# Normalizing the attention output: a K=2 fp32 matmul broadcast in PSUM and VectorE in place of a broadcast DMA and GpSimd

## The chip, the cores and the metric

One Trainium2 chip, all 8 NeuronCores. Each core works on 4 of the 32 sequences of the batch, with no exchange between cores. The metric is the device time of the slowest core, in microseconds (us). Lower is better.

## The reference, cut to what matters

Layer-normed input `xn`, causal attention with 16 heads of 64, a gated feed-forward on weights and activations that are quantized to FP4 and back, and the residual: `x + attn(xn) + ffn(xn)`. For the change only this part counts:

```python
scores = jnp.einsum('bhqd,bhkd->bhqk', Q, K) / math.sqrt(d_k)
scores = jnp.where(causal, scores, -jnp.inf)
probs = jax.nn.softmax(scores, axis=-1)          # exp(scores) / Z, Z = row sum
attn = jnp.einsum('bhqk,bhkv->bhqv', probs, V)
return jnp.einsum('bhsv,hdv->bsd', attn, WO)     # output projection
```

The kernel computes `exp` without the division, sums up numerator and Z, and divides the attention output by Z afterwards: it multiplies by 1/Z. This multiplication is what the change rewrites.

## The kernel before

The program is written by hand, engine by engine: `P.emit(engine, instruction, waits, inc)` appends an instruction with its semaphore waits to the engine's own list, and each engine runs its list in order. First all weights are cast or quantized and stored to HBM. Then each of the 4 sequences of a core (loop over `b`) goes through the same stages, with a barrier over all engines at its start and another before the feed-forward:

1. Layer norm, quantization, transposes and V projection for 16 row tiles (L443 to L527), then Q and K projections (L534 to L558).
2. Attention (L570 to L634): 16 heads, each with 4 chunks of 512 queries. TensorE makes scores (L582, contraction over 64 rows), ScalarE exponentiates (L594), GpSimd masks (L601), TensorE multiplies by V with a column of ones (L608, 65 output rows in `ps_c`), so that row 64 is Z. VectorE casts 64 rows into `atnt` (L619), bf16, heads 2p and 2p+1 in the partitions 0 to 63 and 64 to 127 of slice p. ScalarE copies Z out (L625), and SyncE stores it to HBM, `rz_d` (L631).
3. Normalization: SyncE issues the loads of the output weights (L638) and of the gate and up weights (L643, L645: 5632 KB each), then that of all Z (L649). VectorE takes the reciprocal (L653) and SyncE stores it back (L656). For each head pair p of 8, two DMAs (L666, L671) read one row of 8 KB each from HBM 64 times, into 64 partitions, so that a tile of 128x2048 f32 holds 1/Z of the two heads. GpSimd multiplies `atnt[:, p, :]` by it in place (L676, 128x2048). Two such tiles alternate (`RZBC`, `RZBC2`); the DMA for p+2 waits for the multiplication of p.
4. Output projection (L688 to L715): 16 row tiles t, each 8 slices p by 2 halves of 512 columns, into `ps_a` (L700). For t = 0 the two matmuls of slice p wait for the multiplication of slice p. ScalarE copies `ps_a` out (L708), and SyncE stores it (L712). There is one `ps_a`, so the matmuls of t+1 wait for the copy of t.
5. Barrier, then feed-forward (from L739), which uses all engines.

Of the kernel before, what the change touches and what calls it, by code (L numbers as in the profile page):

```python
# [9 lines left out]
ALU = mybir.AluOpType  # L10
# [47 lines left out]
def build_core_program(nc, S=2048, NB=4, QC=None):  # L58
# [21 lines left out]
    rz_d = nc.dram_tensor("rz_d", [H, S], F32, kind="Internal").ap()  # L80
# [9 lines left out]
    with es:  # L90
# [94 lines left out]
        ps_c = es.enter_context(nc.psum_tensor("ps_c", [128, 1024], F32))  # L185
# [3 lines left out]
        s_w = Sem(es, nc, "s_w")  # L189
# [91 lines left out]
        for win, wout in ((wqt_in, wq_d), (wkt_in, wk_d), (wvt_in, wv_d), (wot_in, wo_d)):  # L281
            for c in range(NCD):
# [36 lines left out]
        for win, wout in ((wg_in, wg_d), (wu_in, wu_d)):  # L319
            for ic in range(NI):  # L320
# [4 lines left out]
                    out=stg, in_=win[ic * 128:(ic + 1) * 128, :]),  # L325
                    waits=[(s_w, s_w.n), (s_ve, stg_rd[wp])], inc=(s_w, 16))
# [33 lines left out]
        for c in range(NCD):  # L360
# [4 lines left out]
                out=stg, in_=wd_in[c * 128:(c + 1) * 128, :]),  # L365
                waits=[(s_w, s_w.n), (s_ve, stg_rd[wp])], inc=(s_w, 16))
# [8 lines left out]
        for b in range(NB):  # L375
# [68 lines left out]
            for t in range(NT):  # L444
# [11 lines left out]
                    waits=[(s_ve, ve_st)], inc=(s_ac, 1))  # L456
# [4 lines left out]
                    waits=[(s_pe, xnb_rd)], inc=(s_ac, 1))  # L461
# [12 lines left out]
                if t >= 1:  # L474
                    pxnq, pt = pending_xnq
                    for c in range(NCD):
# [3 lines left out]
                            waits=([(s_ve, pending_ve), (s_ac, s_ac.n)] if c == 0 else []),  # L480
                            inc=((s_pe, 1) if c == NCD - 1 else None))
# [4 lines left out]
                        waits=[(s_pe, s_pe.n)], inc=(s_ac, 1))  # L486
# [3 lines left out]
                for c in range(NCD):  # L490
                    P.emit("tensor", lambda e, xnb=xnb, c=c: e.transpose(
                        ps_t[:, c * 128:(c + 1) * 128], xnb[:, c * 128:(c + 1) * 128], idn[:]),
                        waits=([(s_ac, s_ac.n), (s_po, po_const)] if c == 0 else []),
                        inc=((s_pe, 1) if c == NCD - 1 else None))
# [4 lines left out]
                    waits=[(s_pe, s_pe.n)], inc=(s_ac, 1))  # L499
                ac_xnt_t = s_ac.n  # L500
                for c in range(NCD):
                    for ci, (ca, cb) in enumerate(bank_chunks(0, D)):
# [4 lines left out]
                            start=(c == 0), stop=(c == NCD - 1)),  # L507
                            waits=([(s_ac, ac_xnt_t), (s_w, w_attn_ld)]
                                   if (c == 0 and ci == 0) else []),
# [24 lines left out]
            for widx, dst in enumerate((qt_sb, kt_sb)):  # L534
                if widx == 1:
                    P.emit("sync", lambda e, wa_sb=wa_sb: e.dma_start(
                        out=wa_sb, in_=wk_d[:]),
# [119 lines left out]
                out=rz_d.rearrange("h (a c) -> (h a) c", a=8), in_=zbuf[:, :]),  # L657
                   waits=[(s_ve, ve_rz)], inc=(s_ws, 16))
            ws_rz = s_ws.n
            po_norm_prev = 0  # L660
            po_norm_p = []
            po_hist = [0, 0]
            for p in range(NP):
                rzbc = vf(RZBC if p % 2 == 0 else RZBC2, S)
                ssem = s_sc if p % 2 == 0 else s_sc2
                P.emit("sync", lambda e, p=p, rzbc=rzbc: e.dma_start(  # L666
                    out=rzbc[0:64, :],
                    in_=rz_d[2 * p:2 * p + 1, :].broadcast_to([64, S])),
                    waits=[(s_ws, ws_rz)] + ([(s_po, po_hist[p % 2])] if po_hist[p % 2] else []),
                    inc=(ssem, 16))  # L670
                P.emit("sync", lambda e, p=p, rzbc=rzbc: e.dma_start(  # L671
                    out=rzbc[64:128, :],
                    in_=rz_d[2 * p + 1:2 * p + 2, :].broadcast_to([64, S])),
                    inc=(ssem, 16))
                sc_rz = (ssem, ssem.n)
                P.emit("gpsimd", lambda e, p=p, atnt=atnt, rzbc=rzbc: e.tensor_tensor(  # L676
                    atnt[:, p, :], atnt[:, p, :], rzbc, op=ALU.mult),
                    waits=[sc_rz, (s_ve, ve_rz), (s_po, s_po.n)],
                    inc=(s_po, 1))
                po_norm_prev = s_po.n  # L680
                po_hist[p % 2] = s_po.n
                po_norm_p.append(s_po.n)
            po_norm = s_po.n

            ws_ot_last = 0
            evac_a = max(pvreader4[0], pvreader4[1])
            for t in range(NT):  # L688
                for p in range(NP):
                    for ci, (ca, cb) in enumerate(bank_chunks(0, D)):  # L690
                        w0 = []
                        if ci == 0:
                            if t == 0:
                                w0 = [(s_po, po_norm_p[p]), (s_w, w_wo_ld)]
                                if p == 0:
                                    w0.append((s_ac, evac_a))
                            elif p == 0:
                                w0 = [(s_ac, evac_a)]
                        P.emit("tensor", lambda e, t=t, p=p, ca=ca, cb=cb, atnt=atnt,
                               wo_sb=wo_sb: e.matmul(  # L700
                            ps_a[:, ca:cb], atnt[:, p, t * 128:(t + 1) * 128],
                            wo_sb[:, p, ca:cb],
                            start=(p == 0), stop=(p == NP - 1)),
                            waits=w0,
                            inc=((s_pe, 1) if (p == NP - 1 and cb == D) else None))
                pe_op = s_pe.n
                ot = vf(OT0 if t % 2 == 0 else OT1, D)
                P.emit("scalar", lambda e, ot=ot: e.copy(ot, ps_a[:]),  # L708
                       waits=[(s_pe, pe_op)] + ([(s_ws, ws_ot_last)] if (t >= 2 and ws_ot_last) else []),
                       inc=(s_ac, 1))  # L710
                evac_a = s_ac.n
                P.emit("sync", lambda e, ot=ot, b=b, t=t: e.dma_start(  # L712
                    out=attn_scr[b * S + t * 128: b * S + (t + 1) * 128, :], in_=ot),
                    waits=[(s_ac, s_ac.n)], inc=(s_ws, 16))
                ws_ot_last = s_ws.n  # L715
# [191 lines left out]
```

How the kernel before makes its waits and increments, by code:

```python
        def run(e, fn=fn, ws=ws, k_inc=k_inc):  # L37
            for h, v in ws:
                e.wait_ge(h, v)
            inst = fn(e)
            if k_inc is not None:
                inst.then_inc(*k_inc)
# [8 lines left out]
        def run(e, ws=ws):  # L51
            for h, v in ws:
                e.wait_ge(h, v)
```

## Time and profile before

| | us |
|---|---|
| median of 2 runs | 8965.6 (8931.3 to 9000.0) |
| the profiled execution | 8982.05 |
| its span, slowest core (core 7) | 8980.5 |
| spans of the 8 cores | 8902.4 to 8980.5 |
| TensorE busy | 5759.1 (64%) |
| VectorE busy | 3092.9 (34%) |
| ScalarE busy | 2404.7 (27%) |
| GpSimd busy | 2394.4 (27%) |

Busy time is a sum over stages with different limits, so it does not tell what one stage is worth. The barriers cut the span into stages that don't overlap. A stage's length is read from the timeline, and what ends last in it from the chain of work. The granted clock of TensorE is given as a share of its full speed: 0.50 is 1.2 GHz, 1.00 is 2.4 GHz.

### The profile page before, as it was taken

Reading aid. Unit: us, or ns where it says so; the run is one execution under the profiler, and the core shown is the slowest. Engines: PE = TensorE matmul, PEld = TensorE weight load, DVE = VectorE, ACT = ScalarE, POOL = GpSimd, SP = SyncE. Lnnn points to the kernel's source line nnn. Section 1 sums busy time; section 2 is a strip of 40 time slices with the busy share of each in tenths; the row PEclk is TensorE's granted clock in tenths of the full one; section 3 lists DMA queues with packets and bytes.
Section 4 is the critical chain, followed back from the end, with each engine's and each line's share of the span. In section 5 each row is a group of like instructions: output and inputs, shape, how many; then the busy total and the mean of one; then the engine's idle time right before and its main releaser. Section 6 shows DMA issues by size and latency. Waiting matters only on the chain.

```text
span 8980.5 us, 80926 instructions; the slowest of 8 cores (8902.4 to 8980.5 us)
## 1 busy us (share of the span) xinstructions
PE 5759.1 (64%) x21136; PEld 2253.1 (25%) x21136; DVE 3092.9 (34%) x5204; ACT 2404.7 (27%) x4112; POOL 2394.4 (27%) x2257
## 2 busy tenths in 40 slices
PE   0000148885777649884777558884777458884777
PEld 0000013221333213221333223221333222221333
DVE  2444460000466550000466550000666530001665
ACT  0000133552111133552111233551111234551111
POOL 0334320112243320112333220111333221112343
PEclk9999967555788666555888666556888676557888
DMA  3222200003100100003100100004111100004000
GB/s 124 56 56 63 76 26 10 1 1 107 78 36 36 54 24 10 1 1 118 73 36 36 52 19 10 1 1 135 56 38 38 52 24 1 1 17 154 36 36 36
DMA packets 142320, 387.95 MB, mean 43 GB/s; under 512 B 77312, under 2 KB 78336, under 8 KB 133120
## 3 DMA queue, kind: packets, MB, share of 16 engines
q1 hardware_dynamic: 141888, 382.77, 12.7%
q8 instruction: 200, 3.28, 0.2%
q14 instruction: 232, 1.90, 0.1%
HBM read 288.88 MB, written 93.85 MB: 43 GB/s over the span
## 4 chain that ended last, share of the span: by engine, by line
PE 38%; DVE 25%; DMA 9%; issue 9%; POOL 8%; ACT 8%; DVEq 1%; SPq 1%; POOLq 0%; ACTq 0%
PE ps_c L608 9%; PE ps_a L582 5%; POOL heap L601 5%; DVE heap L235 5%; DVE heap L226 4%; PE ps_b L582 4%; DVE heap L257 3%; DVE heap L229 3%; PE ps_a L758 3%; PE ps_a L548 3%; PE ps_b L548 3%; DMA heap<-rz_d 3%; PE ps_a L700 2%; DVE heap L238 2%; DVE heap L778 2%
## 5 line engine op out<-in xcount | busy, mean ns | idle before, releaser
L245 POOL TENSOR_TENSOR heap<-heap 128x512 f32<-128x512 f32 (+3 forms) x564 | 913.9, 1620 | 3453.7 <-DVE heap L241 3349.2
L608 PE MATMUL ps_c<-heap 128*65 128x512 bf16 (+3 forms) x2560 | 1175.0, 559 | 294.7 <-ACT heap L594 225.0
L619 DVE CAST heap<-ps_c 64x512 bf16<-64x512 f32 x256 | 174.9, 683 | 2839.7 <-PE ps_c L608 2839.7
L601 POOL TENSOR_TENSOR heap<-heap,tri 128x128 bf16<-128x128 bf16 x1024 | 434.9, 425 | 2577.7 <-ACT heap L594 2467.9
L594 ACT ACTIVATE heap<-ps_a 128x512 bf16<-128x512 f32 (+1 forms) x1280 | 667.6, 573 | 603.4 <-PE ps_a L582 596.7
L247 POOL TENSOR_TENSOR heap<-heap 128x512 f32<-128x512 f32 (+3 forms) x564 | 764.2, 1355 | 82.3 <-POOL heap L245 2.2
L808 PE MATMUL ps_c<-heap 128*128 128x512 bf16 x2816 | 731.6, 428 | 5.0 <-ACT heap L842 5.0
L608 PEld LDWEIGHTS ps_c<-heap 128*65 128x65 bf16 x2560 | 325.1, 130 | 1254.7 <-issue 1248.0
L582 PE MATMUL ps_a<-heap 64*128 64x512 bf16 (+1 forms) x1280 | 630.8, 595 | 0.0
L226 DVE TENSOR_REDUCE heap<-heap 128x32 f32<-128x512 f32 (+3 forms) x564 | 412.4, 731 | 512.9 <-DMA heap<-w_up 173.0
L594 ACT ACTIVATE heap<-ps_b 128x512 bf16<-128x512 f32 (+2 forms) x1280 | 563.8, 503 | 0.1
L700 PE MATMUL ps_a<-heap 128*128 128x512 bf16 x1024 | 269.0, 416 | 450.2 <-POOL heap L676 366.8
L778 DVE TENSOR_TENSOR heap<-heap,ps_a 128x512 f32<-128x512 f32 x192 | 131.9, 687 | 1227.7 <-ACT heap L772 1059.3
L582 PE MATMUL ps_b<-heap 64*128 64x512 bf16 (+2 forms) x1280 | 539.7, 524 | 2.8 <-ACT heap L555 2.8
L303 PE MATMUL ps_t<-idn,heap 128*128 128x128 bf16 x352 | 44.5, 306 | 748.8 <-DVE heap L257 748.8
L235 DVE TENSOR_TENSOR heap<-heap 128x512 f32<-128x512 f32 (+3 forms) x564 | 501.4, 889 | 60.3 <-DVE heap L232 1.9
L257 DVE TENSOR_TENSOR heap<-heap 128x512 bf16<-128x512 f32 (+3 forms) x564 | 412.4, 731 | 290.0 <-POOL heap L247 289.6
L842 ACT COPY heap<-ps_t 128x1024 bf16<-128x1024 bf16 (+1 forms) x192 | 180.7, 941 | 1174.2 <-PE ps_t L837 1174.2
L837 PE MATMUL ps_t<-idn,heap 128*128 128x128 bf16 x1408 | 178.3, 302 | 484.4 <-DVE heap L257 324.6
L758 PE MATMUL ps_a<-heap 128*128 128x512 bf16 x1536 | 468.1, 460 | 18.3 <-DMA attn_scr<-heap 18.3
L504 PE MATMUL ps_b<-heap 128*128 128x512 bf16 x1024 | 370.1, 541 | 87.0 <-ACT heap L496 87.0
L766 PE MATMUL ps_b<-heap 128*128 128x512 bf16 (+1 forms) x1536 | 317.2, 351 | 152.8 <-DVE heap L778 152.8
(73 smaller groups left out, 6168.9 us busy)
## 6 DMA issues: line engine op xcount, KB each, us to landing
heap<-x SPq DMA_DIRECT2D x128, 512.0 KB, 4.0
heap<-rz_d SPq DMA_DIRECT2D x64, 512.0 KB, 6.7
attn_scr<-heap SPq DMA_DIRECT2D x64, 512.0 KB, 2.6
heap<-attn_scr SPq DMA_DIRECT2D x64, 512.0 KB, 4.7
out<-heap SPq DMA_DIRECT2D x64, 512.0 KB, 2.6
heap<-wg_d SPq DMA_DIRECT2D x4, 5632.0 KB, 17.7
heap<-wu_d SPq DMA_DIRECT2D x4, 5632.0 KB, 31.3
heap<-wd_d SPq DMA_DIRECT2D x4, 5632.0 KB, 15.9
```

What stands on the lines that cost most here:

```text
L226: P.emit("vector", lambda e: e.tensor_reduce(m_, src3, axis=AX.X, op=ALU.max, apply_absolute_value=True), waits=[(s_ve, s_ve.n)], inc=(s_v ...
L235: P.emit("vector", lambda e: e.tensor_tensor(u.rearrange("p (b w) -> p b w", w=16), src3, rb, op=ALU.mult), waits=[(s_ve, s_ve.n)], inc=(s ...
L245: P.emit("gpsimd", lambda e: e.tensor_tensor(u, u, M, op=ALU.add), waits=[(s_ve, ve_m), (s_po, s_po.n)], inc=(s_po, 1))
L247: P.emit("gpsimd", lambda e: e.tensor_tensor(u, u, M, op=ALU.subtract), waits=[(s_po, s_po.n)], inc=(s_po, 1))
L257: P.emit("vector", lambda e: e.tensor_tensor(out_bf.rearrange("p (b w) -> p b w", w=16), u.rearrange("p (b w) -> p b w", w=16), scb, op=AL ...
L548: ca=ca, cb=cb: e.matmul(ps[:, ca:cb], wa_sb[:, c, p * 128:(p + 1) * 128], xnt[:, c, qc * QC + ca:qc * QC + cb], start=(c == 0), stop=(c = ...
L582: n=n, kt_sb=kt_sb, qt_sb=qt_sb: e.matmul(ps[:, 0:n], kt_sb[s_ * 64:(s_ + 1) * 64, p_, j * 128:(j + 1) * 128], qt_sb[s_ * 64:(s_ + 1) * 64 ...
L594: P.emit("scalar", lambda e, eb=eb, ps=ps, n=n: e.activation(eb[:, 0:n], ps[:, 0:n], AF.Exp, scale=0.125), waits=[(s_pe, sc_pe[j])], inc=( ...
L601: P.emit("gpsimd", lambda e, eb=eb: e.tensor_tensor(eb[:, 0:128], eb[:, 0:128], tri[:], op=ALU.mult), waits=[(s_ac, ac_exp), (s_po, s_po.n ...
L608: p_=p_, s_=s_, vst=vst, jm=jmax: e.matmul(pv[0:65, off:off + n], vst[:, j, p_ * 2 + s_, 0:65], eb[:, 0:n], start=(j == 0), stop=(j == jm ...
L758: xnqt=xnqt, wgq=wgq: e.matmul(psg[:, 0:ilen], xnqt[:, c, t * 128:(t + 1) * 128], wgq[:, c, i0:i0 + ilen], start=(c == 0), stop=(c == NCD ...
L808: wdq=wdq: e.matmul(ps_c[:, ca:cb], hqt[:, it * 128:(it + 1) * 128], wdq[:, it, ca:cb], start=(it == 0), stop=(it == NI - 1)),
```

## The change

The normalization of stage 3 is rewritten; the attention before it and the output projection behind it stay, but for the semaphore that t = 0 waits for.

- The two broadcast DMAs of a head pair (L666, L671) become one DMA of two rows of `rz_d` into two partitions: 2x2048 f32, 16 KB.
- GpSimd builds, once for each sequence and after the attention's last matmul, a selector `sel2` of 2x128 f32 (a memset and two affine selects): ones in columns 0 to 63 of row 0 and in columns 64 to 127 of row 1.
- For each p and each half of 1024 columns, TensorE runs two fp32 matmuls, `sel2` (2x128) by 512 columns of the two rows, into `ps_c`: the two rows, each broadcast to 64 partitions, now in PSUM.
- VectorE, in place of GpSimd, multiplies 1024 columns of `atnt[:, p, :]` by `ps_c` in place. 16 of these replace 8 of GpSimd's with 2048 columns.
- Both halves use the same `ps_c`: the matmuls of a half wait for the multiplication of the half before.
- All 32 of these matmuls stand in TensorE's list ahead of the output projection.

```diff
-                rzbc = vf(RZBC if p % 2 == 0 else RZBC2, S)
+                zpair = vf(RZBC if p % 2 == 0 else RZBC2, S, parts=2)
-                P.emit("sync", ... e.dma_start(out=rzbc[0:64, :],
-                    in_=rz_d[2 * p:2 * p + 1, :].broadcast_to([64, S])), ...)
-                P.emit("sync", ... e.dma_start(out=rzbc[64:128, :],
-                    in_=rz_d[2 * p + 1:2 * p + 2, :].broadcast_to([64, S])), ...)
-                P.emit("gpsimd", ... e.tensor_tensor(
-                    atnt[:, p, :], atnt[:, p, :], rzbc, op=ALU.mult),
-                    waits=[sc_rz, (s_ve, ve_rz), (s_po, s_po.n)], inc=(s_po, 1))
+                P.emit("sync", lambda e, p=p, zpair=zpair: e.dma_start(
+                    out=zpair[0:2, :], in_=rz_d[2 * p:2 * p + 2, :]),
+                    waits=[(s_ws, ws_rz)]
+                          + ([(s_ve, sc_hist[p % 2])] if sc_hist[p % 2] else []),
+                    inc=(ssem, 16))
+                for half in range(S // HWID):                  # HWID = 1024
+                    for ci in range(nchunk):                   # 2 of CWID = 512
+                        P.emit("tensor", ... e.matmul(
+                            ps_c[:, ci * CWID:(ci + 1) * CWID], sel2[0:2, :],
+                            zpair[0:2, half * HWID + ci * CWID: half * HWID + (ci + 1) * CWID],
+                            start=True, stop=True),
+                            waits=([sc_rz, (s_po, po_sel)]
+                                   + (... [(s_ve, ve_norm_last)]) if ci == 0 else []), ...)
+                    P.emit("vector", ... e.tensor_tensor(
+                        atnt[:, p, half * HWID:(half + 1) * HWID],
+                        atnt[:, p, half * HWID:(half + 1) * HWID],
+                        ps_c[:, 0:HWID], op=ALU.mult),
+                        waits=[(s_pe, pe_bc), (s_ve, s_ve.n)], inc=(s_ve, 1))
...
-                                w0 = [(s_po, po_norm_p[p]), (s_w, w_wo_ld)]
+                                w0 = [(s_ve, ve_norm_p[p]), (s_w, w_wo_ld)]
```

## Rows read from the trace of the kernel before

**Rows 1.** The page: span, and busy time of each engine.
```profile
span 8980.5 us, 80926 instructions; the slowest of 8 cores (8902.4 to 8980.5 us)
PE 5759.1 (64%) x21136; PEld 2253.1 (25%) x21136; DVE 3092.9 (34%) x5204; ACT 2404.7 (27%) x4112; POOL 2394.4 (27%) x2257
```

**Rows 2.** Instructions of line L676: duration, idle before it, who waited.
```profile
L676 POOL TENSOR_TENSOR heap<-heap x32: 4076/4077/4080, 2182.3 to 8160.9; 128x2048 bf16<-128x2048 bf16 x32
  DMA heap<-rz_d: 265.4, 32
  PE ps_a L700: 366.8, 32
```

**Rows 3.** Timeline, first sequence: start, length, engine, line, count [idle before].
```profile
2125.25 0.29 PE L608 MATMUL ps_c<-heap 128*65 128x128 bf16 x1 [0.17 <-POOL heap L601]
2125.71 0.68 DVE L619 CAST heap<-ps_c 64x512 bf16<-64x512 f32 x1 [14.29 <-PE ps_c L608]
2172.25 0.32 SPq L656 DMA_DIRECT2D rz_d<-heap  x1
2174.02 0.52 SPq L666 DMA_DIRECT2D heap<-rz_d  x1
...
2182.29 4.08 POOL L676 TENSOR_TENSOR heap<-heap 128x2048 bf16<-128x2048 bf16 x1 [57.18 <-DMA heap<-rz_d]
...
2222.60 4.08 POOL L676 TENSOR_TENSOR heap<-heap 128x2048 bf16<-128x2048 bf16 x1 [1.16 <-DMA heap<-rz_d]
...
2226.93 1.01 PE L700 MATMUL ps_a<-heap 128*128 128x512 bf16 x2 [4.23 <-POOL heap L676]
2228.03 1.01 ACT L708 COPY heap<-ps_a 128x1024 f32<-128x1024 f32 x1 [101.82 <-PE ps_a L700]
...
2229.19 6.42 PE L700 MATMUL ps_a<-heap 128*128 128x512 bf16 x16 [1.25 <-ACT heap L708]
2229.57 0.15 PEld L700 LDWEIGHTS ps_a<-heap 128*128 128x128 bf16 x1 [0.28 <-issue]
...
2233.84 0.15 PEld L700 LDWEIGHTS ps_a<-heap 128*128 128x128 bf16 x1 [0.28 <-issue]
...
2236.86 3.61 PE L700 MATMUL ps_a<-heap 128*128 128x512 bf16 x16 [1.25 <-ACT heap L708]
```

**Rows 4.** Timeline, the same stage in the second to fourth sequence.
```profile
4166.43 0.32 SPq L656 DMA_DIRECT2D rz_d<-heap  x1
4220.79 1.01 PE L700 MATMUL ps_a<-heap 128*128 128x512 bf16 x2 [3.56 <-POOL heap L676]
4223.05 6.18 PE L700 MATMUL ps_a<-heap 128*128 128x512 bf16 x16 [1.25 <-ACT heap L708]
6206.84 5.86 PE L700 MATMUL ps_a<-heap 128*128 128x512 bf16 x16 [1.25 <-ACT heap L708]
8167.52 5.16 PE L700 MATMUL ps_a<-heap 128*128 128x512 bf16 x16 [1.25 <-ACT heap L708]
```

**Rows 5.** Stretches: length, busy time of each engine (count), clock, DMA.
```profile
core 7: us, PE busy (x) PEld busy (x) DVE busy (x) ACT busy (x) POOL busy (x), PEclk, DMA share, GB/s
1700.00:1800.00 100.00, 87.38 (x211) 24.38 (x209) 7.52 (x11) 53.72 (x118) 18.69 (x44) 0.50 0.00 1
2126.00:2174.00 48.00, 0.00 (x0) 0.00 (x0) 2.15 (x2) 0.21 (x1) 0.00 (x0) 0.50 0.78 290
2174.00:2228.00 54.00, 8.09 (x16) 1.10 (x16) 0.00 (x0) 0.00 (x0) 32.61 (x8) 0.50 0.70 156
2237.00:2267.00 30.00, 21.54 (x96) 8.84 (x94) 0.00 (x0) 6.04 (x6) 0.00 (x0) 1.00 0.26 105
```

**Rows 6.** Groups by shape: count, busy us, mean ns, idle before.
```profile
L817 DVE TENSOR_TENSOR heap<-ps_c,heap 128x1024 f32<-128x1024 f32 x64 | 78.4, 1224 | 81.0 <-PE ps_c L808 74.0 <-DVE heap L257 1.1
L257 DVE TENSOR_TENSOR heap<-heap 128x1024 bf16<-128x1024 f32 x44 | 53.6, 1218 | 4.9 <-POOL heap L247 4.9
L608 PEld LDWEIGHTS ps_c<-heap 128*65 128x65 bf16 x2560 | 325.1, 130 | 1254.7 <-issue 1248.0
```

**Rows 7.** DMA issues: count, KB of each, median us to landing.
```profile
rz_d<-heap SPq DMA_DIRECT2D x4, 128.0 KB, 1.7
```

**Rows 8.** Timeline of GpSimd at the program's start.
```profile
1.20 0.20 POOL L209 MEMSET tri<- 128x128 bf16 x1
1.61 0.29 POOL L210 TENSOR_SCALAR_AFFINE_SELECT idn<-idn 128x128 bf16<-128x128 bf16 x1 [0.21 <-POOL tri L209]
```

More of the change, by code:

```diff
@@ L659, in build_core_program @@
             ws_rz = s_ws.n
-            po_norm_prev = 0
-            po_norm_p = []
-            po_hist = [0, 0]
+            ve_norm_p = []
+            sc_hist = [0, 0]
+            sel2 = vf(EXPB_BASE, 128, parts=2)
+            P.emit("gpsimd", lambda e, sel2=sel2: e.memset(sel2[:], 1.0),
+                   waits=[(s_pe, pe_attn_done), (s_po, s_po.n)], inc=(s_po, 1))
+            P.emit("gpsimd", lambda e, sel2=sel2: e.affine_select(
+                out=sel2[:], in_=sel2[:], pattern=[[1, 128]], compare_op=ALU.is_ge,
+                fill=0.0, base=0, channel_multiplier=-64),
+                waits=[(s_po, s_po.n)], inc=(s_po, 1))
@@ L663, in build_core_program @@
+            P.emit("gpsimd", lambda e, sel2=sel2: e.affine_select(
+                out=sel2[:], in_=sel2[:], pattern=[[-1, 128]], compare_op=ALU.is_ge,
+                fill=0.0, base=63, channel_multiplier=64),
+                waits=[(s_po, s_po.n)], inc=(s_po, 1))
+            po_sel = s_po.n
+            ve_norm_last = 0
             for p in range(NP):
-                rzbc = vf(RZBC if p % 2 == 0 else RZBC2, S)
+                zpair = vf(RZBC if p % 2 == 0 else RZBC2, S, parts=2)
                 ssem = s_sc if p % 2 == 0 else s_sc2
[L666 to L670, printed above, removed]
@@ L671, in build_core_program @@
-                P.emit("sync", lambda e, p=p, rzbc=rzbc: e.dma_start(
-                    out=rzbc[64:128, :],
-                    in_=rz_d[2 * p + 1:2 * p + 2, :].broadcast_to([64, S])),
+                P.emit("sync", lambda e, p=p, zpair=zpair: e.dma_start(
+                    out=zpair[0:2, :], in_=rz_d[2 * p:2 * p + 2, :]),
+                    waits=[(s_ws, ws_rz)]
+                          + ([(s_ve, sc_hist[p % 2])] if sc_hist[p % 2] else []),
                     inc=(ssem, 16))
                 sc_rz = (ssem, ssem.n)
-                P.emit("gpsimd", lambda e, p=p, atnt=atnt, rzbc=rzbc: e.tensor_tensor(
-                    atnt[:, p, :], atnt[:, p, :], rzbc, op=ALU.mult),
-                    waits=[sc_rz, (s_ve, ve_rz), (s_po, s_po.n)],
-                    inc=(s_po, 1))
@@ L680, in build_core_program @@
[L680 to L683, printed above, removed]
+                HWID = min(1024, S)
+                CWID = min(512, S)
+                for half in range(S // HWID):
+                    nchunk = HWID // CWID
+                    for ci in range(nchunk):
+                        P.emit("tensor", lambda e, zpair=zpair, half=half, ci=ci,
+                               HWID=HWID, CWID=CWID: e.matmul(
+                            ps_c[:, ci * CWID:(ci + 1) * CWID], sel2[0:2, :],
+                            zpair[0:2, half * HWID + ci * CWID: half * HWID + (ci + 1) * CWID],
+                            start=True, stop=True),
+                            waits=([sc_rz, (s_po, po_sel)]
+                                   + ([(s_ve, s_ve.n), (s_ac, s_ac.n)]
+                                      if (p == 0 and half == 0) else
+                                      [(s_ve, ve_norm_last)])
+                                   if ci == 0 else []),
+                            inc=((s_pe, 1) if ci == nchunk - 1 else None))
+                    pe_bc = s_pe.n
+                    P.emit("vector", lambda e, p=p, half=half, atnt=atnt, HWID=HWID: e.tensor_tensor(
+                        atnt[:, p, half * HWID:(half + 1) * HWID],
+                        atnt[:, p, half * HWID:(half + 1) * HWID],
+                        ps_c[:, 0:HWID], op=ALU.mult),
+                        waits=[(s_pe, pe_bc), (s_ve, s_ve.n)], inc=(s_ve, 1))
+                    ve_norm_last = s_ve.n
@@ L686, in build_core_program @@
+                sc_hist[p % 2] = s_ve.n
+                ve_norm_p.append(s_ve.n)
+            ve_norm = s_ve.n
             ws_ot_last = 0
```

## Prediction

> **What bounds the kernel now.** I read the page first, for the span and the engines' shares. No engine is full: TensorE is busy 64% of 8980.5 us, the others about a third each [rows 1]. That average says nothing about the normalization, so I went on to the instructions of its line L676. GpSimd has 32 multiplications of 4.08 us, 8 for each sequence; before them it was idle for 265.4 us until the broadcast DMAs had landed, and TensorE waited 366.8 us for them in all [rows 2]. Both totals include the first wait of each sequence, in which the chain was still held by loads and the reciprocal. So the timeline must say how long the stage itself is.
>
> In the first sequence, SyncE issues the store of 1/Z at 2172.25 and the first broadcast at 2174.02. The first multiplication starts at 2182.29, the last at 2222.60, and the last two matmuls of t = 0 start at 2226.93 and take 1.01, until 2227.94 [rows 3]. So the stage that the change touches is 2227.94 - 2174.02 = 53.9 us. Between the first and the last multiplication there are 7 steps in 40.31 us, 5.76 each, of which 4.08 is GpSimd's own work and 1.7 the wait for the next broadcast. Counted from the issue of the store, the first sequence takes 2227.94 - 2172.25 = 55.7 us and the second 4221.80 - 4166.43 = 55.4 [rows 3, 4]. It is one stage, four times over.
>
> Two things follow. Nothing else runs beside it: in 54 us, TensorE is busy for 8.09, GpSimd for 32.61, VectorE and ScalarE for nothing [rows 5]. Each us taken from it or added is a us of the total. And it is small: 4 x 53.9 = 216 us, 2.4% of the span. If it vanished whole, the kernel would only just be faster by more than 2%, which is about what a measurement of this kernel can tell from no change.
>
> **The change, part by part.** I rebuild the first sequence on the clock of the trace, with both chains written as times.
>
> *Selector.* GpSimd's memset and affine select of 128x128 took 0.20 and 0.29 us [rows 8]; the new ones have 2 rows. Three take under 1 us. They start behind the attention's last matmul (2125.5), and nobody needs them before 2174. The cover is the loads of gate and up weights, in which GpSimd does nothing for 48 us [rows 5]. Cost: nothing; without that cover under 1 us.
>
> *DMA.* One transfer of 16 KB in place of two broadcasts. The trace has no such load. Its bounds are 1.7 us, in which the store of 128 KB landed [rows 7], and 8.3 us, which the first broadcast pair took (2174.02 to 2182.29, rows 3 hold both). I take 2.3, near the small transfer, since little data moves and only the fixed part is left. TensorE then starts at 2174.0 + 2.3 + 0.1 = 2176.4, about 6 us earlier than GpSimd did. Only p = 0 pays for a landing: p = 1 is issued with it, and the transfer for p+2 goes out when p is done and has a whole pair's time to land. SyncE has nothing else to do meanwhile; the first output store comes only behind t = 0.
>
> *Matmul.* A bf16 matmul of 512 columns at the low clock: the weight loads that start at 2229.57 and at 2233.84 are ten apart, so 0.427 us each [rows 3]. Two in a row, with fill and drain, took 1.01 = 2 x 0.427 + 0.16. No fp32 matmul is in the trace. The lower bound is the bf16 price, 0.43. For the upper I reason from the operands: both are twice as wide as in that row, and a product of two numbers in two halves each has four half products, so four bf16 passes, 4 x 0.427 = 1.71 us. I take this upper value: with fewer passes some of the four half products would be missing, and nothing in the trace says that they are free. Nor does a row say that contracting 2 rows is cheaper than 128, so I charge by columns alone. Two matmuls of a half: 8 x 0.427 + 0.16 = 3.58 us.
>
> The Trainium skill (FP8 and Floating Point Precision, section TensorE Precision Notes) says that true FP32 makes four passes through the array, high and low part of one operand by high and low of the other. By that the sum is the one below; no row of this trace shows it.
>
> *Clock.* Through the stage the granted clock is 0.50, 1.2 GHz, and in the attention, with TensorE busy for 87.38 of 100 us by matmuls of 64 contracted rows or 65 output rows, it is 0.50 too; in the output projection, dense 128x128 matmuls, it is 1.00 [rows 5]. The new matmuls use 2 rows and pause for VectorE in each half, so they resemble the attention more. I take 0.50.
>
> *VectorE.* The nearest row is L817, 128x1024 with one operand in PSUM: 1.22 us; with a bf16 output L257 takes 1.22 as well [rows 6]. The handovers: TensorE to VectorE 0.17 (2125.54 to 2125.71), a reader of PSUM to TensorE 0.15 (2229.04 to 2229.19) [rows 3].
>
> *One half* is strictly serial, because `ps_c` is single: 3.58 + 0.17 + 1.22 + 0.15 = 5.12 us. A head pair is 10.2 us where it was 5.76. That VectorE does 1024 columns in 1.22 where GpSimd needed 4.08 for 2048 helps; the four fp32 matmuls beside it, 6.8 us, take more than it gives.
>
> *Sum for one sequence.* 2176.4 + 15 x 5.12 = 2253.2; the last two matmuls stream until 2256.6. Now t = 0 of the output projection follows, which before was spread between the multiplications, all but its last 1.01 us hidden. 14 of its 16 matmuls: 14 x 0.427 = 6.0, until 2262.6. The last multiplication is done by about 2258.2 and so hidden behind them. The last pair ends at 2263.6. That is 35.7 us later than 2227.94. Part comes back: t = 1 was the first dense stretch before and ran at the low clock, 6.42, 6.18, 5.86 and 5.16 us for 16 matmuls against 3.61 at the high one [rows 3, 4], mean 2.3 more. Now t = 0 is that first dense stretch, and I count t = 1 at 3.61. Net: +33.4 us a sequence, +134 us in four.
>
> The profiled execution took 8982 us: 9116. The median of the runs shown is 16 us below it, so in terms of the median I forecast 8965.6 + 134 = **9099 us**, 1.5% slower, within the 2%. All cores do the same work, so the slowest gets the same addition.
>
> **Rivals.**
>
> *The clock rises.* In a half TensorE works 3.58 of 5.12 us, 70%; if that is enough, a matmul of 512 columns costs (3.61 - 0.16) / 16 = 0.216 [rows 3], two fp32 ones 8 x 0.216 + 0.16 = 1.89, a half 3.43. 2176.4 + 15 x 3.43 + 1.73 + 14 x 0.216 + 0.6 = 2233.1; +5.2 - 2.3 = +2.9 a sequence, +12 in all: 8978. For it: the output projection rises within its first dense tile. Against: the attention is at 87% and doesn't [rows 5]. The Trainium skill (TensorE: Matmul & The Clock Gate, Part 1) holds that half rate is the default and that activity lifts it; the attention row disagrees if busy time alone is meant. Chance 0.15.
>
> *Fewer passes.* If the fp32 matmul streams once, a pair is 1.01 and a half 2.55: 2176.4 + 15 x 2.55 + 0.85 + 6.0 + 1.0 = 2222.5, -5.4 - 2.3 = -7.7 a sequence, -31 in all: 8935. The DMA wait of 1.7 us a pair and the early start would then be worth something. Against: the width of the operands. Chance 0.08.
>
> *The other side: over 2% slower, by weight loads.* The trace's loads lie beside matmuls of other weights. An fp32 matmul has to bring in two halves of its weights in turn, and if each of the four passes waits for its load, 0.13 us by the row of L608 [rows 6], a half gains 8 x 0.13 = 1.04, a sequence 16.6, the four 67: 9166, +2.2%. It decides from +179 us in all, that is 11.4 us a sequence above my sum, 0.36 us for each of 32 matmuls: from 2.07 us for an fp32 matmul of 512 columns. A landing of 8.3 in place of 2.3 us adds 24 us and would not do it alone. Against: loads hide in every dense row of this trace. Chance 0.17.
>
> That the change does nothing is no case: the stage is alone on the path.
>
> **How the numbers follow.** Forecast 0.60, clock 0.15, fewer passes 0.08, loads 0.17. The range takes in the forecast, the DMA's upper bound (9123), the raised clock (8978) and half of the loads' case (to 9170); it leaves out fewer passes and the loads' tail: 8965 to 9170. The likeliest case's own range is 9080 to 9125. Slower by over 2% needs the loads' case, or mine with both costs at their upper end: 0.18. Faster by over 2% would need the stage to shrink from 54 to 9 us, which no case does: 0.01. Within 2%: 0.81.
>
> **What would show it.** In the profile after: the two matmuls of a half take 3.6 us together (1.9 would be the raised clock, 1.0 one pass, over 4.3 the loads); VectorE's multiplication takes 1.22; from one to the next 5.1 us; the clock of the stretch 0.50; from the first new DMA to the end of t = 0 some 90 us instead of 54; t = 1 in 3.6. I am wrong if the matmuls differ from 1.71, if TensorE waits for the small DMA more than once a sequence, or if the total moves otherwise than by four times the stage.

## The result, and the profile after

| | before | after |
|---|---|---|
| median (runs) | 8977.5 us (10) | 9069.0 us (11) |
| range | 8929.2 to 9015.2 | 9046.7 to 9136.3 |
| span of the profiled execution, slowest core | 8980.5 us | 9051.6 us |

The ratio of the means (8967.7 and 9070.3 us) is 1.0114, 95% interval 1.0083 to 1.0146: the changed kernel is slower by 102 us, within 74 and 131, so by less than 2%. The forecast was +134 us, a little beyond that interval; the medians differ by 91.5 us and the lowest runs by 118.

First the page of the changed kernel. Its groups answer to [rows 1] and show the new instructions.

```profile
span 9051.6 us, 81694 instructions; the slowest of 8 cores (9016.9 to 9051.6 us)
PE 5862.7 (65%) x21392; PEld 2301.0 (25%) x21392; DVE 3172.1 (35%) x5268; ACT 2404.6 (27%) x4112; POOL 2268.0 (25%) x2237
...
L690 PE MATMUL ps_c<-heap 2*128 2x512 f32 x256 | 239.8, 1088 | 302.7 <-DMA heap<-rz_d 209.8
```

TensorE has 256 more matmul records for the 128 matmuls that were added: each fp32 matmul leaves two. GpSimd lost its 32 multiplications and is busy for 126 us less, VectorE for 79 us more. None of this says what the stage costs; the timeline does. These are its lines for the first sequence (start, length, engine, line, shape, count, idle time before), with the weight loads (PEld) only of the first half. They answer to [rows 3].

```profile
2138.77 0.32 SPq L656 DMA_DIRECT2D rz_d<-heap  x1
2140.55 66.06 SPq L678 DMA_DIRECT2D heap<-rz_d  x8
2142.94 0.49 PEld L690 LDWEIGHTS ps_c<-heap 2*128 2x128 f32 x2 [52.14 <-issue]
2142.97 3.75 PE L690 MATMUL ps_c<-heap 2*128 2x512 f32 x4 [51.98 <-DMA heap<-rz_d]
2143.96 0.33 PEld L690 LDWEIGHTS ps_c<-heap 2*128 2x128 f32 x1 [0.52 <-issue]
2144.81 0.33 PEld L690 LDWEIGHTS ps_c<-heap 2*128 2x128 f32 x1 [0.52 <-issue]
2146.90 1.22 DVE L701 TENSOR_TENSOR heap<-heap,ps_c 128x1024 bf16<-128x1024 bf16 x1 [8.21 <-PE ps_c L690]
...
2148.26 3.75 PE L690 MATMUL ps_c<-heap 2*128 2x512 f32 x4 [1.54 <-DVE heap L701]
2152.19 1.22 DVE L701 TENSOR_TENSOR heap<-heap,ps_c 128x1024 bf16<-128x1024 bf16 x1 [4.07 <-PE ps_c L690]
2153.56 3.75 PE L690 MATMUL ps_c<-heap 2*128 2x512 f32 x4 [1.54 <-DVE heap L701]
...
2225.99 6.20 PE L725 MATMUL ps_a<-heap 128*128 128x512 bf16 x16
2226.24 1.22 DVE L701 TENSOR_TENSOR heap<-heap,ps_c 128x1024 bf16<-128x1024 bf16 x1 [4.07 <-PE ps_c L690]
2232.29 1.01 ACT L733 COPY heap<-ps_a 128x1024 f32<-128x1024 f32 x1 [140.62 <-PE ps_a L725]
...
2233.44 3.61 PE L725 MATMUL ps_a<-heap 128*128 128x512 bf16 x16 [1.25 <-ACT heap L733]
```

From one start of TensorE to the next it is 2153.56 - 2148.26 = 5.30 us for a half: 3.75 of matmuls, 0.18 of handover, 1.22 of multiplication, 0.15 back. Two engines take turns, and one always waits: VectorE 4.07 us, TensorE 1.54. From the first small DMA to the end of t = 0 the stage takes 2232.19 - 2140.55 = 91.6 us, where it was 53.9. The last multiplication does lie beside t = 0, and t = 1 does take 3.61 us, here and in the other sequences.

The chain of the window 2140 to 2240 says the same in shares: TensorE's broadcast 60%, VectorE's multiplication 18%, and the transfer that used to be waited for 2%.

```profile
by line: PE ps_c L690 60.2%; DVE heap L701 18.5%; PE ps_a L725 11.7%; issue 4.8%; ACT heap L733 2.0%; DMA heap<-rz_d 1.9%; DMA rz_d<-heap 1.7%; DVEq L39 0.6%; ACTq L39 0.0%; SPq L39 0.0%
```

Busy times by stretch (columns as in [rows 5]), the normalization and then the projection:

```profile
2143.00:2226.00 83.00, 59.85 (x65) 18.49 (x65) 18.31 (x15) 0.00 (x0) 0.00 (x0) 0.50 0.01 1
2233.00:2263.00 30.00, 21.79 (x97) 9.10 (x98) 0.00 (x0) 6.37 (x7) 0.00 (x0) 1.00 0.26 105
```

TensorE is busy for 60 of 83 us at 0.50, and for 22 of 30 us at 1.00. The shares are alike, 72% and 73%; the clock is not. What sets it apart became the main question of the experiments.

### The profile page after: what moved, and what is told of

Its sections match the earlier page's. It is cut to its first block, busy times and chain, and to the rows that moved or that the text cites. A ratio compares the mean times of both kernels' runs of the same rounds, so it can differ in the third digit from the quotient of the medians.

```text
span 9051.6 us, 81694 instructions; the slowest of 8 cores (9016.9 to 9051.6 us)
## 1 busy us (share of the span) xinstructions
PE 5862.7 (65%) x21392; PEld 2301.0 (25%) x21392; DVE 3172.1 (35%) x5268; ACT 2404.6 (27%) x4112; POOL 2268.0 (25%) x2237
## 4 chain that ended last, share of the span: by engine, by line
PE 40%; DVE 25%; issue 9%; DMA 8%; ACT 8%; POOL 8%; DVEq 1%; SPq 1%; POOLq 0%; ACTq 0%
PE ps_c L608 9%; PE ps_a L582 5%; POOL heap L601 5%; DVE heap L235 5%; DVE heap L226 4%; PE ps_b L582 4%; DVE heap L257 3%; DVE heap L229 3%; PE ps_a L783 3%; PE ps_c L690 3%; PE ps_a L548 3%; PE ps_b L548 2%; PE ps_a L725 2%; DVE heap L238 2%; DVE heap L803 2%
## 5 line engine op out<-in xcount | busy, mean ns | idle before, releaser
L608 PE MATMUL ps_c<-heap 128*65 128x512 bf16 (+3 forms) x2560 | 1175.1, 558 | 296.0 <-ACT heap L594 228.9
L608 PEld LDWEIGHTS ps_c<-heap 128*65 128x65 bf16 x2560 | 325.8, 130 | 1254.8 <-issue 1248.4
L783 PE MATMUL ps_a<-heap 128*128 128x512 bf16 x1536 | 463.7, 456 | 19.2 <-DMA attn_scr<-heap 19.2
L690 PE MATMUL ps_c<-heap 2*128 2x512 f32 x256 | 239.8, 1088 | 302.7 <-DMA heap<-rz_d 209.8
```

The lines of the kernel that those rows point to most:

```text
L608: p_=p_, s_=s_, vst=vst, jm=jmax: e.matmul(pv[0:65, off:off + n], vst[:, j, p_ * 2 + s_, 0:65], eb[:, 0:n], start=(j == 0), stop=(j == jm ...
L690: HWID=HWID, CWID=CWID: e.matmul(ps_c[:, ci * CWID:(ci + 1) * CWID], sel2[0:2, :], zpair[0:2, half * HWID + ci * CWID: half * HWID + (ci + ...
L783: xnqt=xnqt, wgq=wgq: e.matmul(psg[:, 0:ilen], xnqt[:, c, t * 128:(t + 1) * 128], wgq[:, c, i0:i0 + ilen], start=(c == 0), stop=(c == NCD ...
```

## The experiments

To compare stages between kernels I measured, on all 8 cores and for all 4 sequences, from the start of the store of 1/Z (L656) to the first copy of `ps_a`; the table has the mean for one sequence. "Weight preparation" is the time from the start to the first load of x, before any line that was edited; the table has its mean over the cores.

| kernel | ratio to before (95%) | stage, us | weight preparation, us |
|---|---|---|---|
| before, first profile | 1 | 56.3 | 1053 |
| before_again | one run | 55.7 | 1047 |
| after | 1.0114 (1.0083 to 1.0146) | 93.5 | 1040 |
| after_again | one run | 93.5 | 1032 |
| e1_bf16 | 0.9928 (0.9890 to 0.9966) | 49.2 | 1033 |
| e2_twops | 1.0017 (0.9991 to 1.0042) | 65.1 | 1034 |
| e3_rows128 | 1.0006 (0.9958 to 1.0053) | 65.3 | 1034 |
| e4_dvemul | 1.0008 (0.9972 to 1.0044) | 48.4 | 1050 |
| e6_best | 0.9815 (0.9757 to 0.9872) | 29.6 | 1036 |
| e6_again | 0.9857 (0.9797 to 0.9918) | 29.6 | 1036 |
| e7_warm | one run | 92.3 | 1041 |
| e8_best128 | 0.9856 (0.9784 to 0.9928) | 28.2 | 1035 |
| e9_rows64 | one run | 93.0 | 1036 |
| e10_extradma | 1.0389 (1.0319 to 1.0459) | 93.5 | 1035 |

### e1_bf16: what do the four passes cost?

```diff
-            sel2 = vf(EXPB_BASE, 128, parts=2)
+            sel2 = vb(EXPB_BASE, 128)[0:2, :]
...
-                zpair = vf(RZBC if p % 2 == 0 else RZBC2, S, parts=2)
+                zpair = vb(RZBC if p % 2 == 0 else RZBC2, S)[0:2, :]
```

Behind the reciprocal VectorE also casts 1/Z to bf16, and the store and the loads of the pairs move bf16. The attention output is so scaled by a 1/Z rounded to bf16.

> Of the changed kernel: selector and 1/Z in bf16 (VectorE rounds 1/Z to bf16 behind the reciprocal, 0.3 us; the rows and their DMA are half as long), everything else alike. Theory, four passes of a fp32 matmul are the cost: the two matmuls of a half take 1.0 us in place of 3.75, a half 2.55 in place of 5.29, the stage from the store to the end of t = 0 is 93.5 - 15 x 2.74 - 2.6 = 50 us, and the kernel is 35 us faster than before (ratio 0.996), 175 us faster than with fp32. Rival, the two-row operand or the handovers cost the time: the matmuls stay near 1.9 us each and the stage above 85.

The timeline of e1_bf16, two halves:

```profile
2134.12 1.01 PE L694 MATMUL ps_c<-heap 2*128 2x512 bf16 x2 [1.54 <-DVE heap L705]
2135.31 1.22 DVE L705 TENSOR_TENSOR heap<-heap,ps_c 128x1024 bf16<-128x1024 bf16 x1 [1.33 <-PE ps_c L694]
2136.68 1.00 PE L694 MATMUL ps_c<-heap 2*128 2x512 bf16 x2 [1.54 <-DVE heap L705]
```

1.01 in place of 3.75 us for two matmuls, 2.56 in place of 5.30 for a half, one record for a matmul in place of two. The multiplication and the handovers take what they took, so the fp32 format costs 2.74 us a half, and 16 halves of it are 43.8 of the 44.3 us by which the stage is shorter (93.5 to 49.2). With bf16 the same change beats the kernel before (0.9928, interval below 1). The theory holds; the rival, that two-row operands or handovers are slow, is out. The records of the fp32 matmuls start 0.85 us apart (the weight loads at 2143.96 and 2144.81 of the changed kernel), which is twice the 0.427 of a bf16 matmul, and a matmul has two of them: four times the bf16 time. The Trainium skill (FP8 and Floating Point Precision, TensorE Precision Notes) says that true FP32 takes four passes through the array. The trace agrees in the time; whether it is four passes or one slow stream, no run here tells apart.

### e2_twops: what does the single ps_c cost?

```diff
+                    psn = ps_c if half == 0 else ps_b
...
-                            ps_c[:, ci * CWID:(ci + 1) * CWID], sel2[0:2, :],
+                            psn[:, ci * CWID:(ci + 1) * CWID], sel2[0:2, :],
...
-                                      [(s_ve, ve_norm_last)])
+                                      [(s_ve, ve_bank[half])])
```

> Of the changed kernel: the halves alternate between ps_c and ps_b (free in this stage), so that TensorE can work on one half while VectorE multiplies the other. Still fp32. Theory, the single ps_c makes matmul and multiplication serial: a half then costs TensorE's own 3.42 us, the stage is 93.5 - 15 x 1.87 = 65.5 us, 28 a sequence or 112 us in all less than the changed kernel, so about 0 to +30 us against before (ratio 1.000 to 1.003). Rival, TensorE's pauses for VectorE keep the clock low, and without them it rises: then a half costs 1.8 to 2 us and the stage is about 45 us, ratio 0.99.

The timeline of e2_twops, then its busy times by stretch:

```profile
2162.36 3.62 PE L692 MATMUL ps_c<-heap 2*128 2x512 f32 x4
2162.74 1.22 DVE L703 TENSOR_TENSOR heap<-heap,ps_b 128x1024 bf16<-128x1024 bf16 x1 [2.19 <-PE ps_b L692]
2165.78 3.62 PE L692 MATMUL ps_b<-heap 2*128 2x512 f32 x4
```

```profile
2155.00:2210.00 55.00, 54.59 (x64) 21.08 (x64) 18.32 (x15) 0.00 (x0) 0.00 (x0) 0.50 0.01 2
```

A half now takes 3.42 us, which is 8 x 0.427, and the multiplication lies beside it. The stage fell from 93.5 to 65.1 us, as expected, and the ratio from 1.0114 to 1.0017. The rival fell with it: TensorE is busy for 54.59 of 55 us without a pause, and the granted clock still stands at 0.50. So it is not VectorE's turn in each half that keeps the clock down.

### e3_rows128, e9_rows64 and e7_warm: what keeps the clock down?

e3_rows128 contracts 128 rows; the rows 2 to 127 of the selector and of both tiles are zero, so the sums are the same. GpSimd clears the tiles while the weights load, and the small DMAs wait for that.

```diff
-            sel2 = vf(EXPB_BASE, 128, parts=2)
+            sel2 = vf(EXPB_BASE, 128)
+            for zoff in (RZBC, RZBC2):
+                P.emit("gpsimd", lambda e, zz=vf(zoff, S): e.memset(zz, 0.0), ...)
...
-                            ps_c[:, ci * CWID:(ci + 1) * CWID], sel2[0:2, :],
-                            zpair[0:2, half * HWID + ...],
+                            ps_c[:, ci * CWID:(ci + 1) * CWID], sel2[:, :],
+                            zpair[:, half * HWID + ...],
```

> Of the changed kernel: the fp32 matmuls contract 128 rows in place of 2 (GpSimd clears both tiles while the weights load; selector rows 2 to 127 are zero), same result. 
The timeline of e3_rows128 from its first matmul on, then its stretches:

```profile
2135.28 3.56 PE L694 MATMUL ps_c<-heap 128*128 128x512 f32 x4 [52.04 <-DMA heap<-rz_d]
2139.02 1.22 DVE L705 TENSOR_TENSOR heap<-heap,ps_c 128x1024 bf16<-128x1024 bf16 x1 [8.27 <-PE ps_c L694]
2140.39 1.95 PE L694 MATMUL ps_c<-heap 128*128 128x512 f32 x4 [1.54 <-DVE heap L705]
2142.52 1.22 DVE L705 TENSOR_TENSOR heap<-heap,ps_c 128x1024 bf16<-128x1024 bf16 x1 [2.28 <-PE ps_c L694]
```

```profile
2135.00:2140.00 5.00, 3.56 (x4) 1.18 (x4) 0.98 (x1) 0.00 (x0) 0.00 (x0) 0.65 0.00 0
2140.00:2191.00 51.00, 28.98 (x60) 10.26 (x61) 17.34 (x15) 0.00 (x0) 0.00 (x0) 1.00 0.01 2
```

The same matmuls, with VectorE's turn between them as before, but 128 rows: on this core and in this sequence the clock rises within the first half and stays at 1.00, 2.4 GHz, although TensorE is now busy for only 57% of the stretch. Two matmuls take 1.95 us, a half 3.50, the stage 65.3. In all 32 cases (8 cores, 4 sequences) the clock is up from the fourth half on at the latest; in 5 of them the very last half took 2.7 to 3.6 us again, so it is not held without exception. I had held the other outcome likelier (0.6, as zeros seemed to be little activity). It was wrong.

e9_rows64 is e3_rows128 with `sel2[0:64, :]` and `zpair[0:64, ...]`.

> Of e3_rows128: 64 contracted rows in place of 128. If the clock follows how much of the array is in use, this lies between 2 rows (0.50 throughout) and 128 rows (1.00 from the second half on). The attention's score matmuls have 64 rows and stay at 0.50 at 87% busy, so I expect 3.75 us for the two matmuls of a half and a stage of 93 us; if they take 1.95 us, the row count needed is below 64 and the attention's low clock comes from something else, its 65-row outputs for one.

One line of its timeline, then one stretch:

```profile
2143.15 3.75 PE L694 MATMUL ps_c<-heap 64*128 64x512 f32 x4 [1.54 <-DVE heap L705]
```

```profile
2137.00:2220.00 83.00, 58.99 (x64) 18.64 (x64) 18.31 (x15) 0.00 (x0) 0.00 (x0) 0.50 0.01 1
```

64 rows behave as 2 do, 3.75 us at 0.50, the stage 93.0; of the 512 halves on all cores, none takes less than 3.7 us, here as in the changed kernel. Row counts between 64 and 128 were not tried, nor 64 rows in an unbroken stream.

e7_warm goes at it from the other end: it puts 216 dense 128x128 bf16 matmuls, whose output nobody reads, ahead of the normalization of the changed kernel, the last 16 behind the reciprocal.

> Of the changed kernel: 216 dense 128x128 bf16 matmuls of 512 columns, whose result nobody reads, run while the weights load, the last 16 behind the reciprocal, so that the clock is at 1.00 when the normalization starts. If two rows at 70% can keep a clock that is already up, the two fp32 matmuls of a half take 1.9 us throughout and the stage (store to end of t = 0) is about 60 us. If they can't, the first half or two take 1.9 and the rest 3.75, and the stage is 88 to 92 us, against 93.5. I expect the second. It also gives the price of an fp32 matmul at the high clock: 0.86 us if it scales with the clock.

The timeline of e7_warm:

```profile
2163.89 4.73 PE L676 MATMUL ps_b<-heap,idn 128*128 128x512 bf16 x15 [3.26 <-DVE heap L653]
2168.54 1.98 PE L696 MATMUL ps_c<-heap 2*128 2x512 f32 x4
2172.07 2.45 PE L696 MATMUL ps_c<-heap 2*128 2x512 f32 x4 [1.54 <-DVE heap L707]
2176.06 3.75 PE L696 MATMUL ps_c<-heap 2*128 2x512 f32 x4 [1.54 <-DVE heap L707]
```

The two-row matmuls start at the high clock, 1.98 us, lose it in the second half, 2.45, and run at 3.75 from the third to the last; on every core and in every sequence it is gone by the third half. Two rows neither raise the clock nor keep it. All three runs and the pair of stretches in e2_twops and e3_rows128 (99% busy at 0.50, 57% busy at 1.00) go one way: in this kernel the share of time in which TensorE is busy does not tell the clock of the broadcast; the rows that its matmuls contract do. The contracted rows are not the whole of it: about half of the attention's matmuls contract 128 rows but give only 65 output rows (L608), and the stretch 1700 to 1800 with them is at 0.50 [rows 5]. The Trainium skill (TensorE: Matmul & The Clock Gate, Part 1) speaks of how busy the engine has been; read as busy time, e2_twops contradicts it.

### e4_dvemul: who set the pace before?

```diff
-                P.emit("gpsimd", lambda e, p=p, atnt=atnt, rzbc=rzbc: e.tensor_tensor(
+                P.emit("vector", lambda e, p=p, atnt=atnt, rzbc=rzbc: e.tensor_tensor(
```

This is the kernel before, with its broadcast DMAs, and the multiplication on VectorE.

> Of the kernel before: the broadcast DMAs stay, only the multiplication moves from GpSimd to VectorE (128x2048 in one instruction). Theory, the broadcast DMAs are nearly the bound: VectorE takes 2.3 us in place of 4.08, but a head pair still takes 4.5 to 5.2 us in place of 5.76, since the next tile lands no earlier; the stage loses 5 to 9 us a sequence, ratio 0.996 to 0.998. Rival, GpSimd was the bound: a pair falls to 4 us or less, the stage loses 14 us, ratio 0.994.

The instructions of its line L676, then three of them on the timeline:

```profile
L676 DVE TENSOR_TENSOR heap<-heap x32: 2291/2292/2293, 2159.2 to 8068.3; 128x2048 bf16<-128x2048 bf16 x32
```

```profile
2163.91 2.29 DVE L676 TENSOR_TENSOR heap<-heap 128x2048 bf16<-128x2048 bf16 x1 [2.42 <-DMA heap<-rz_d]
2169.55 2.29 DVE L676 TENSOR_TENSOR heap<-heap 128x2048 bf16<-128x2048 bf16 x1 [3.35 <-DMA heap<-rz_d]
2174.23 2.29 DVE L676 TENSOR_TENSOR heap<-heap 128x2048 bf16<-128x2048 bf16 x1 [2.39 <-DMA heap<-rz_d]
```

VectorE takes 2.29 us where GpSimd took 4.08, but a pair still takes 5.2 us (10.32 for the two steps shown; 5.09 on average over the seven of this sequence), since VectorE waits 2.4 to 3.4 us for the next broadcast. The stage loses 7 to 8 us a sequence. The DMAs were the bound beneath GpSimd. In the whole time it can't be seen: the stage's 29 to 32 us are 0.3%, and the ratio is 1.0008 (0.9972 to 1.0044).

### e6_best and e8_best128: a version that beats both

Two of the findings together, bf16 (e1_bf16) and two PSUM tiles (e2_twops), and with them a new order: the t = 0 matmuls of pair p-1 stand behind the broadcasts of pair p, so that they lie beside VectorE's work again. No run has the new order alone.

```diff
+                for pp_ in ([p - 1] if p >= 1 else []) + ([p] if p == NP - 1 else []):
+                    for ci, (ca, cb) in enumerate(bank_chunks(0, D)):
+                        P.emit("tensor", ... e.matmul(
+                            ps_a[:, ca:cb], atnt[:, p, 0:128], wo_sb[:, p, ca:cb],
+                            start=(p == 0), stop=(p == NP - 1)),
+                            waits=([(s_ve, ve_norm_p[pp_]), ...] if ci == 0 else []), ...)
...
-                for p in range(NP):
+                for p in (range(NP) if t else ()):
```

> Of the changed kernel: bf16 selector and 1/Z (as in e1_bf16), halves alternating between ps_c and ps_b (as in e2_twops), and the t = 0 matmuls of pair p-1 placed behind the broadcast matmuls of pair p. Theory: each pair then costs VectorE's 2 x 1.35 us and TensorE's 2.6 us beside it; stage 1.8 + 2.0 + 1.0 + 8 x 2.7 + 1.3 = 28 us against 55.7 before, t = 1 slow again, so -27 us a sequence, -110 us, ratio 0.988 (0.985 to 0.992). Rival: VectorE and TensorE hinder each other in PSUM, or TensorE's handovers add up, and a pair costs 4 us: stage 38 us, ratio 0.992.

> e6_best once more, on the same chip as e8_best128: ratio to the kernel before 0.983 to 0.990 (the stage's own part is 26 us a sequence, 104 us or 1.2%), stage 29.6 us.

The groups of e6_again by shape (count, busy us, mean ns, idle before):

```profile
L707 DVE TENSOR_TENSOR heap<-heap,ps_b 128x1024 bf16<-128x1024 bf16 x32 | 39.1, 1221 | 3.8 <-DVE heap L707 0.7
L707 DVE TENSOR_TENSOR heap<-heap,ps_c 128x1024 bf16<-128x1024 bf16 x32 | 39.1, 1221 | 29.5 <-PE ps_c L696 28.9
```

At this multiplication VectorE waits 28.9 us for TensorE in all four sequences, where the changed kernel has 277.9 us of it. The stage is 29.6 us, about half of that before. Ratios 0.9815 and 0.9857 on two chips, both intervals wholly below 1; the stage accounts for 4 x 26 = 105 us or 1.2%, and the rest is not explained by it.

e8_best128 adds the 128 rows of e3_rows128.

> Of e6_best: the bf16 broadcast matmuls contract 128 rows (selector rows 2 to 127 and both tiles cleared) as in e3_rows128, so that the clock rises. A matmul of 512 columns then takes 0.22 us in place of 0.43, and VectorE alone sets the pace of a pair, 2 x 1.33 us; the stage is 26 to 27 us in place of 29.6, and t = 1 runs in 3.6 us in place of 5.7: -4 to -5 us a sequence, 16 to 20 us in all, ratio to e6_best 0.998. Rival: with bf16 TensorE works only 40% of the time, which does not raise the clock even with 128 rows; then nothing changes.

The timeline of e8_best128, late in the stage:

```profile
2168.36 0.59 PE L700 MATMUL ps_c<-heap 128*128 128x512 bf16 x2 [0.86 <-DMA heap<-rz_b]
2169.13 1.22 DVE L711 TENSOR_TENSOR heap<-heap,ps_c 128x1024 bf16<-128x1024 bf16 x1
2170.46 1.22 DVE L711 TENSOR_TENSOR heap<-heap,ps_b 128x1024 bf16<-128x1024 bf16 x1
...
2181.94 6.44 PE L745 MATMUL ps_a<-heap 128*128 128x512 bf16 x16 [1.25 <-ACT heap L753]
```

Two matmuls take 0.59 us, so the clock did rise, and VectorE now works without a gap, 1.33 us a half. But the stage only falls to 28.2 us, since VectorE had been nearly the bound already, and t = 1 takes 6.44 us: at the stage's end TensorE is busy for 0.94 us of the 4 from 2178 to 2182, and from 2182 to 2186 the clock is at 0.50 again. Of the expected 16 to 20 us only 6 came in the stage (4 x 1.4), too little to be seen in the ratio (0.9856 beside 0.9857). TensorE also waits here for the small DMA of the next pair, 0.86 us, which becomes late when a pair is over in 2.7 us.

### before_again, after_again and e10_extradma: where is the rest of the difference?

The stage grew by 4 x 37.2 = 149 us and t = 1 gave back 9 (from the first copy of `ps_a` to the second, 7.04 us before and 4.86 after); that makes +140, and the timed runs say +102 (74 to 131).

> The kernel before, unchanged, for a second profile. The sum of the stage lengths of the changed kernel grew by 37.2 us a sequence from the store of 1/Z to the end of t = 0, 149 in all, and the whole by only about 100. Theory: the rest is scatter of other stages between two executions (weight preparation 1053 before and 1040 after; the Q and K projections 484 us on six cores but 545 and 555 on cores 6 and 7 of the profile before; output projection behind t = 0). Then this profile has the 55 to 57 us stage again, and the weight preparation and the Q and K projections lie somewhere else than in the first. Rival: the change itself shortens them, by taking 33 MB of HBM reads away from each core; then this profile repeats 1053 and the output projection of 326 us.

> The changed kernel once more, for a second profile. Expected: stage 93.5 us a sequence again, output projection behind t = 0 near 310 us in all, weight preparation anywhere from 1033 to 1055; so that against the second profile of before the whole differs by 130 to 145 us, and the stage alone by 4 x 37 to 38.

The stage repeats to 0.6 us. Two things outside it don't.

One is the Q and K projections, an unedited line. In the first profile of before, core 0 and core 7 differ there (line L548, first core 0, then core 7; duration in ns, minimum, median, maximum):

```profile
L548 PE MATMUL ps_b<-heap x1024: 379/379/379, 1376.9 to 7405.4; 128*128 128x512 bf16 x171
L548 PE MATMUL ps_b<-heap x1024: 379/435/438, 1373.9 to 7456.1; 128*128 128x512 bf16 x171
```

On cores 6 and 7 most matmuls of 512 columns took 435 in place of 379 ns, in stretches with a granted clock of 0.81 (as in a stretch of the projection, 1380 to 1440 us).

```profile
1380.00:1440.00 60.00, 57.13 (x218) 23.47 (x216) 0.00 (x0) 14.17 (x14) 0.00 (x0) 0.81 0.03 10
```

It made the two projections 545 and 555 us long in all, against 483 to 491 on the other six, and core 7 the slowest by 35 us. before_again and after have 483 to 491 on all eight; after_again has 554 and 555 on cores 6 and 7, and 505 and 501 on cores 4 and 5, whose last sequence alone has it. So it comes and goes with the execution, not with the change, and the difference of the first two profiled spans (9051.6 - 8980.5 = 71) is not the effect.

The pair to compare is before_again and after, where no core has it in these projections. Their slowest spans are 8919.8 and 9051.6 us, +132, and the mean over the eight cores differs by +143. The stages give 4 x 37.8 = +151, t = 1 gives back 8, and weight preparation (1047 and 1040) another 7: +136, and the forecast was +134. The timed +102 is a difference of means, and in that set the mean of before lies 39 us above its lowest run, that of after 24; part of what is missing is thus how the executions happened to fall.

The other is weight preparation. All three profiles with the broadcast DMAs in the program (before, before_again, e4_dvemul) have 1047 to 1053 us, the others 1032 to 1041. It is not on every core: in each of the three, two or three cores have 1035 to 1042, as in the other kernels, and the rest 1050 to 1060; and e7_warm, without the broadcast DMAs, has 1050 and 1052 on two cores. At least a part lies in slower loads of the gate and up weights: on the slowest cores VectorE waited for them 338.0 us in before_again (core 2, 1057 us) and 324.4 in after_again (core 6, 1034 us), all 44 loads.

```profile
L226 DVE TENSOR_REDUCE heap<-heap 128x64 f32<-128x1024 f32 x44 | 53.7, 1220 | 338.0 <-DMA heap<-w_up 174.1 <-DMA heap<-w_gate 163.8
L226 DVE TENSOR_REDUCE heap<-heap 128x64 f32<-128x1024 f32 x44 | 53.7, 1220 | 324.4 <-DMA heap<-w_up 166.7 <-DMA heap<-w_gate 157.7
```

Here e10_extradma was to tell whether the reads' presence in the program does it.

```diff
+            for p in range(NP):
+                for hh in range(2):
+                    P.emit("sync", ... e.dma_start(out=junk[64:128, :],
+                        in_=rz_d[2 * p + hh:2 * p + hh + 1, :].broadcast_to([64, S])),
+                        waits=[(s_ve, ve_norm), (s_ws, s_ws.n)], inc=(s_ws, 16))
```

> Of the changed kernel: behind the normalization SyncE issues the 16 broadcast reads of the kernel before (64 times 8 KB each) once more, one after another, into partitions nobody reads. The question is the weight preparation at the program's start, which no edit touches: 1047 to 1053 us in the three profiles of kernels with the broadcast reads, 1032 to 1041 in ten without. If having these reads in the program is what lengthens it, this profile shows 1047 or more; if it is something else in the program or scatter, 1032 to 1041. I expect the second, since the reads come only at 2200 us. The output projection gets longer by up to 60 us a sequence, as its stores wait behind the extra reads.

Weight preparation took 1035 us: in this profile the reads' presence did not lengthen it. The output projection grew by 64 us a sequence, and the ratio is 1.0389. What makes the first 1050 us of the program 14 us shorter stays open; that it goes with these kernels in fourteen profiles (three against eleven) is shown, why is not, and with three on one side chance is not wholly out. With it the account is 149 - 9 - 14 = +126 us, within the interval of the timed runs.

## Why the prediction was right, point by point

- *The stage is alone on the path.* Right. Between before_again and after, its growth less t = 1 is +143, the mean over the cores differs by +143 and the slowest core by +132.
- *Selector.* Right: three instructions of 0.2 to 0.3 us, under cover.
- *DMA 2.3 us, paid once a sequence.* Right: TensorE started 2.42 us after the issue, against 2.4, and waited for this DMA 4 times.
- *Matmul 1.71 us, four passes, columns alone.* Right: 3.42 us for two in a stream. Behind a wait two take 3.75, not 3.58, 0.17 us a half or 2.7 a sequence too little in my sum. In e2_twops, without a wait, two take 3.62; the other 0.13 lies between the first record and the second (0.98 us in place of 0.85), which fits a weight load that is not hidden there, though no run isolates it. The rival with exposed loads needed 4.62; by e2_twops all loads are hidden in a stream. That an fp32 matmul costs four bf16 ones was reasoned from the width of the operands, and no row before the change had one; e1_bf16 bears it out.
- *Clock 0.50.* Right, by the right comparison (few rows, as in the attention), but I gave "70% busy may raise it" 0.15. In e2_twops 99% does not.
- *VectorE 1.22, handovers 0.17 and 0.15.* Right: 1.22, 0.18, 0.15.
- *One half 5.12.* Measured 5.30; the stage, 89.6 forecast, 91.6 measured.
- *t = 0 exposed, t = 1 at 3.61.* Right. t = 0 took 6.2 and not 7.0 us, as the clock rose within it.
- *Fewer passes: 2.55 us a half, faster than before.* This rival did not happen, but its working is confirmed by e1_bf16: 2.56.
- *The sum, +134.* The stage and t = 1 gave +140. That the timed difference is 102 comes from outside the stage, which I had taken as fixed: weight preparation, 14 us with an open cause, and how the executions fell. "The total moves by four times the stage" holds between the two undisturbed profiles and not in the timed means.

## What to carry to other kernels

Price a matmul by its format before using it to broadcast: fp32 costs four times bf16 here, and bf16 alone took the change from 1.0114 to 0.9928. Matmuls of 2 contracted rows left TensorE at its lower clock in this kernel even when they ran for 55 us without a pause (e2_twops); filling up with zero rows, cleared while the weights load, took two of them from 3.75 to 1.95 us. Before moving work off a slow engine, ask what is late next: behind GpSimd's 4.08 us stood broadcast DMAs of 5 us a pair.

## What the runs showed of the hardware that I had not expected

- The clock with zero rows: 128 contracted rows, 126 of them zero, got 1.00 at 57% busy; 2 rows got 0.50 at 72% and at 99% busy, 64 rows at 71%.
- An fp32 matmul leaves two records, 0.85 us apart at 0.50, and 1.95 us for four records at 1.00.
- Dense stretches on two cores of one die ran at 0.81 in some executions (435 in place of 379 ns a matmul) while the die's other two did not, or only in the last sequence; it made the Q and K projections of the two cores 60 to 70 us longer in all.
- The first 1050 us of the program differ by 14 us in the mean over the cores between kernels whose instructions there are the same; the cause is open.
